# An attention and ternary-FFN kernel: stores of o on ScalarE's queue, Wv loaded before the first keys, and three steps of the attention half reordered

## The diff under test

Five edits, all in the attention half:

1. Every store of o is issued by ScalarE. Those of batch 0 of a group come after pT_hi of batch 1; those of batch 1 after the next group's first exponent (even groups) or right after o itself (odd groups). The loads of o in the second half wait on counts of the stores that wrote their rows.
2. The load of Wv is issued before that of the first keys.
3. shift is made by two one-column tensor_scalar steps instead of one two-column scalar_tensor_tensor, with a count each, and a normalisation waits for its own column.
4. In odd groups the two normalisations follow the exponent of batch 0 instead of leading it.
5. The second sum of weights of a group moves on VectorE: in even groups behind pT_lo of batch 1 and the statistics of x, in odd groups behind pT_lo and the first qT_lo of the next stage.

```diff
@@ block.sync
-            def store_o(g, u):
-                eng.wait_ge(o_ok[u], g + 1)
-                eng.dma_start(o_b[2 * g + u, :, :], ob[:, u, :]).then_inc(o_out[u], 16)
...
+            eng.dma_start(raw(4), wvT).then_inc(pw_in[4], 16)
             load_k(0, 0)
-            eng.dma_start(raw(4), wvT).then_inc(pw_in[4], 16)
...
             load_w(4)
-            store_o(0, 0)
             load_v(1, 1)
-            store_o(0, 1)
...
             def load_o(i, u):
+                last = (2 * P * (i + 1) - 1) // TQ
+                for n in range(2):
+                    eng.wait_ge(o_out[n], 16 * ((last + 2 - n) // 2))
                 eng.wait_ge(ot_mm[u], i)
...
@@ block.scalar
             def normalise(n, u):
-                act.wait_ge(shift_ok, n - 1)
+                act.wait_ge(shift_ok, 2 * n - 3 + u)
...
                 o(g, 0)
                 pt(g, 1)
+                store_o(g, 0)
...
             def odd(s, ks=()):
                 g = 2 * s + 1
+                exp(g, 0)
+                store_o(g - 1, 1)
                 if s < SUPER - 1:
                     normalise(g + 2, 0)
                     normalise(g + 2, 1)
-                exp(g, 0)
                 v(g, 1)
...
                     sign_w(ks[0])
+                store_o(g, 0)
                 if s < SUPER - 1:
                     qk(s + 1, 0)
                 else:
-                    store_o(g, 0)
                     oT_high(0, 1)
                 o(g, 1)
-                if s == SUPER - 1:
-                    store_o(g, 1)
+                store_o(g, 1)
@@ block.vector
             def scale_shift(n):
                 inverse(n)
-                V.scalar_tensor_tensor(out=shift[:, :], in0=mv[:, :, 0], scalar=-1.0, in1=rstd[:, :],
-                                       op0=ALU.mult, op1=ALU.mult).then_inc(shift_ok, 1)
+                for u in range(2):
+                    V.tensor_scalar(shift[:, u:u + 1], rstd[:, u:u + 1], mv[:, u, 0:1], -1.0, ALU.mult, ALU.mult).then_inc(shift_ok, 1)
...
-                if ws:
-                    magnitudes(ws[1])
                 pt(g, 1)
                 if s < SUPER - 1:
                     stats(g + 3)
+                if ws:
+                    magnitudes(ws[1])
                 v(g + 1, 0)
...
-                if ws:
-                    magnitudes(ws[1])
                 pt(g, 1)
                 if s < SUPER - 1:
                     qk(s + 1, 0)
+                if ws:
+                    magnitudes(ws[1])
```

More of the change, by code:

```diff
@@ L296, in _ @@
             load_k(2, 1)
-            store_o(1, 0)
             load_v(2, 1)
-            store_o(1, 1)
             load_k(3, 0)
@@ L309, in _ @@
             load_w(10)
-            store_o(2, 0)
             load_v(3, 1)
-            store_o(2, 1)
             load_k(4, 0)
@@ L319, in _ @@
             load_k(4, 1)
-            store_o(3, 0)
             load_v(4, 1)
-            store_o(3, 1)
             load_k(5, 0)
@@ L330, in _ @@
             load_k(5, 1)
-            store_o(4, 0)
             load_v(5, 1)
-            store_o(4, 1)
             load_w(15)
@@ L337, in _ @@
             load_k(6, 1)
-            store_o(5, 0)
             load_w(16)
             load_v(6, 1)
-            store_o(5, 1)
             load_k(7, 0)
@@ L351, in _ @@
             load_k(7, 1)
-            store_o(6, 0)
             load_v(7, 1)
-            store_o(6, 1)
             load_w(20)
@@ L370, in _ @@
             for u in range(2):
-                eng.wait_ge(o_out[u], 16 * (GROUPS - 1))
                 load_o(0, u)
@@ L386, in _ @@
             for u in range(2):
-                eng.wait_ge(o_out[u], 16 * GROUPS)
                 load_o(PAIRS - 1, u)
```

## The program it belongs to

```python
def reference(x, ctx, g_xattn, g_ffn, wq, wk, wv, wo, w1, w2, w3):   # x (16,112,512), ctx (16,375,512)
    h = layernorm(x)
    q, k_new, v_new = h @ wq.T, h @ wk.T, h @ wv.T
    k, v = concat([ctx, k_new], 1), concat([ctx, v_new], 1)           # 375 + 112 keys
    o = softmax(q @ k.T / sqrt(512)) @ v
    x = x + tanh(g_xattn) * (o @ wo.T)
    h = layernorm(x)                                                  # BitNet feed-forward, hidden 1408
    a = silu(bitlinear(h, w1)) * bitlinear(h, w3)
    return x + tanh(g_ffn) * bitlinear(a, w2)
    # bitlinear: activations rounded to 8 bits per row, weights to {-1, 0, 1} by their mean magnitude
```

## The kernel as it stood

| | |
|---|---|
| median of 3 runs | 392.09 us (389.92 to 394.12) |
| profiled execution | 390.8 us, its span 388.8 us |
| granted TensorE clock | 1.0 throughout |
| TensorE / VectorE / ScalarE / GpSimd busy | 97% / 60% / 53% / 54% |
| waits of the SyncE queue for stores of o | 9.7 us |

### Its profile

One profiled execution on the slowest core, in us unless ns is written; L12 is line 12 of the kernel. 1 busy time (PEld: TensorE's weight loads), 2 busy tenths in 40 slices (PEclk: granted clock), 3 DMA queues, 4 the chain that ended last, 5 costly groups with the idle time before them and its releaser, 6 DMA issues.

```text
span 388.8 us, 5776 instructions
## 1 busy us (share of the span) xinstructions
PE 378.6 (97%) x1916; PEld 278.3 (72%) x1927; DVE 232.3 (60%) x480; ACT 206.5 (53%) x318; POOL 210.7 (54%) x155
## 2 busy tenths in 40 slices
PE   6999999999999999999999999999999999999996
PEld 5898867898878897778887778888664444444454
DVE  5796475344645322543112433678899788989875
ACT  3544454325453367575556454465754765564653
POOL 4448999881699953699845790002232244244121
PEclk9999999999999999999999999999999999999999
DMA  6956796874677851674865486657323344645532
GB/s 208 350 222 208 281 280 214 280 255 151 181 237 264 286 193 42 227 239 125 292 209 212 145 278 214 215 210 259 54 35 76 83 80 105 108 99 109 117 100 81
DMA packets 44412, 71.20 MB, mean 183 GB/s; under 512 B 27364, under 2 KB 27620, under 8 KB 44132
## 3 DMA queue, kind: packets, MB, share of 16 engines
q1 hardware_dynamic: 44132, 70.43, 58.8%
q10 hardware_dynamic: 256, 0.46, 0.3%
HBM read 57.38 MB, written 7.34 MB: 166 GB/s over the span
## 4 chain that ended last, share of the span: by engine, by line
PE 67%; POOL 12%; DVE 8%; DMA 6%; ACT 3%; issue 3%; SPq 0%; DVEq 0%; ACTq 0%; POOLq 0%
PE bank L1225 57%; POOL v_lo L467 5%; PE bank L1465 4%; POOL kT_lo L453 3%; POOL v_hi L465 2%; DVE hid L1095 2%; DMA ffn_raw<-wffn 2%; DMA vraw<-ctx 2%; PE bank L1333 2%; POOL kT_hi L451 1%; DMA wraw<-wqT 1%; DVE wk_lo L897 1%; PE bank L1315 1%; PE bank L1235 1%; ACT hid L754 1%
## 5 line engine op out<-in xcount | busy, mean ns | idle before, releaser
L1225 PE MATMUL bank<-ffn_ternary,xqT 128*128 128x512 bf16 (+1 forms) x330 | 68.6, 361 | 1.1 <-DVE hid L1095 0.8
L1225 PEld LDWEIGHTS bank<-ffn_ternary,xqT 128*128 128x128 bf16 x336 | 32.2, 98 | 37.2 <-issue 4.6
L467 POOL TENSOR_TENSOR v_lo<-vraw,v_hi 125x1536 fp32r<-125x1536 f32 x16 | 56.1, 3507 | 1.3
L496 POOL TENSOR_SCALAR hq<-hid 128x768 bf16<-128x768 f32 (+1 forms) x26 | 19.9, 777 | 59.9 <-ACT hid L760 59.9
L453 POOL TENSOR_TENSOR kT_lo<-kraw,kT_hi 128x1500 fp32r<-128x1500 f32 x16 | 50.2, 3137 | 1.3
L754 ACT ACTIVATE hid<-bank,xdq 128x512 f32<-128x512 f32 (+1 forms) x42 | 25.9, 642 | 31.7 <-PE bank L1225 31.5
L451 POOL TENSOR_SCALAR kT_hi<-kraw 128x1500 fp32r<-128x1500 f32 x16 | 23.1, 1445 | 33.5 <-PE bank L1225 30.1
L465 POOL TENSOR_SCALAR v_hi<-vraw 125x1536 fp32r<-125x1536 f32 x16 | 23.7, 1482 | 18.3 <-PE bank L1225 8.2
L485 POOL TENSOR_SCALAR xc<-xc,xmul 128x512 f32<-128x512 f32 x14 | 9.7, 692 | 42.7 <-DVE xmul L1089 42.7
L1465 PE MATMUL bank<-ffn_ternary,hqT 128*128 128x512 bf16 x138 | 32.2, 379 | 0.3
L1095 DVE SCALAR_TENSOR_TENSOR hid<-bank,xdq,hid 128x512 f32<-128x512 f32 (+1 forms) x42 | 28.6, 699 | 5.1 <-ACT hid L754 5.0
(11 more groups left out here) (162 smaller groups left out, 934.3 us busy)
## 6 DMA issues: line engine op xcount, KB each, us to landing
ffn_raw<-wffn SPq DMA_DIRECT2D x24, 704.0 KB, 5.3
vraw<-ctx SPq DMA_DIRECT2D x16, 768.0 KB, 4.7
kraw<-ctxT SPq DMA_DIRECT2D x16, 750.0 KB, 5.5
ot<-o_dram SPq DMA_DIRECT2D x14, 256.0 KB, 3.1
x<-x SPq DMA_DIRECT2D x7, 512.0 KB, 4.6
out<-yb SPq DMA_DIRECT2D x13, 256.0 KB, 2.2
xb<-x SPq DMA_DIRECT2D x14, 224.0 KB, 4.9
o_dram<-ob SPq DMA_DIRECT2D x14, 224.0 KB, 4.9
```

Source lines behind the costliest of these rows:

```text
L467: eng.tensor_tensor(vv[LO][0:CK, u, 0:3, :], vraw[0:CK, :, :], fr(vv[HI][0:CK, u, 0:3, :]), ALU.subtract).then_inc(v_split[u], 1)
L496: eng.tensor_scalar(hq[:, u, a], hid[:, u, a], -MAGIC, 1.0, ALU.add, ALU.mult).then_inc(hq_ok[u], 1)
L1225: ins = nc.tensor.matmul(dst, a, b, start=(n == 0), stop=(n == len(pairs) - 1))
```

## Measured

Run time went up by 0.62%.

The changed kernel takes 394.21 us (median of 22 runs, 392.33 to 397.74) against 391.13 for the kernel before (22 runs, 389.92 to 395.53). The ratio is **1.0062** [1.0041, 1.0082]: slower by 0.6%, where 0.2% faster was forecast. It is inside the 1% that the prediction called hard to tell from no change, but with 22 runs on each side it is not no change, and the median lies above the upper end of the forecast range, 393.9. The profiled execution took 392.61 us with a span of 390.5, against 390.8 and 388.8: 1.7 us more in the span, 0.1 around it.

The account below looks back on a forecast made before the run. TensorE, busy 97%, was taken as the bound, leaving only its idle time to gain. Terms -0.36 (exponent), -0.43 (stores) and zeros gave -0.8 us: 391.3 from the 392.09 median, range 388.8 to 393.9.

Parts of the forecast that it names:

- Exponent first, -0.36: Odd groups, prob's transposes near 172 us: the exponent, ready up to 1.5 us earlier, removes TensorE's stall, gaining 0.36 us.
- The cover named for v_hi and pT_lo: Odd groups, behind the earlier exponent: ScalarE's outputs come about 1 us later, within 1.97 us of room; cost nothing.
- Stores, -0.43: Stores of o leaving the SyncE queue: an FFN weight arrives sooner, removing TensorE's stall at 192.99, gaining 0.43 us.
- Without it the weight is there at least 0.47 us sooner: SyncE queue at 182.83: without the store's issue, the FFN weight lands at least 0.47 us sooner, more than the 0.43 lost.
- Sums moved, 0: Moved sums of weights: the 0.49 us stall at 51.06 goes but returns at 60.60; later keys are covered; net 0.
- Cost 0; it would show only beyond 9 us: Odd groups: later keys starve GpSimd about 3 us near 77, covered by its 9.34 us wait for TensorE; cost 0.
- shift in steps, 0: VectorE's shift: two small steps cost 0.1 to 0.2 us more work, may save up to 1.3; taken as 0.
- Wv first, 0: Start of the kernel: keys land some 3.6 us later, Wv some 2.5 earlier; taken as 0, with -0.2 and +1.0 kept.
- the lock bites back: Rival, at the start: wk_lo holds GpSimd's kT_lo, which holds wv_lo; net +0.2 us (392.3) or +1.0 (393.1); chance 0.24.
- +1.0 case: Start: kT_lo, pushed back by wk_lo, delays wv_lo's end to 27.5, moving the GpSimd chain about +1.0 us.
- a stall between 22 and 28 us: Profile after, TensorE's timeline at the start: a stall there was named as a sign that the forecast was wrong.
- the GpSimd operations all ran undelayed in this trace: Start, Wv ahead of the keys: the row given for taking 0, while keeping -0.2 and +1.0 us.

## Review

### Why the prediction was wrong, point by point

- **Exponent first, -0.36: right where it was looked for**, wrong as a gain. The stall before prob's transposes near 172 is gone in all kernels with the edit. But alone it is taken back at 193.86. The cover named for v_hi and pT_lo held: no stall there.
- **Stores, -0.43: wrong in the changed kernel.** The step that failed is "Without it the weight is there at least 0.47 us sooner", which leaves out how long the transfer takes. In the changed kernel the slab load near 184 is issued directly behind the keys' load, as the chain shows:

```profile
181.44 3.15 POOL kT_lo L436
...
184.60 0.33 SPq L241
...
184.98 7.15 DMA ffn_raw<-wffn
```

  Both are released by GpSimd's kT_lo, so no store had to be in front for it to be late, and its transfer took 7.15 us (6.87 in the earlier trace rows), queued behind the keys' 750 KB. The stall stays at 0.75 - 0.21 = 0.54 us by starts. With the stores alone on ScalarE the stall was gone: from the issue of the keys to the rounding it took 6.57 us there, 7.55 in the changed kernel, 7.73 before, and 8.38 with Wv at its old place. So the step holds or fails with a transfer time that differs between profiles by more than the 0.43 us at stake. A term was missing besides: 0.2 to 0.3 us around the span, which the prediction held constant at 2.0.
- **Sums moved, 0: wrong, and the first of the two steps that turned the sign.** The step that failed is "Cost 0; it would show only beyond 9 us". The prediction followed the late keys to GpSimd ("starves about 3 us near 77": 3.50 us at 80.00) and stopped there, since GpSimd had 9.34 us of slack. The second consumer was not followed: the same queue carries the next slab, whose sum is an instruction of VectorE in front of kT_lo. Lost: 0.67 us at 94.28, and by the same route over ScalarE's rounding 0.38 at 156.33. SyncE's own wait for the sums rose with it, from 31.4 us before:

```profile
SPq L251 <- DVE wabs L920: 44.7, 10, 6.7
```

- **shift in steps, 0: right as a bound in this change, wrong as a judgement.** Beside the moved sums it saves a 3.10 us hold, which was not weighed with it.
- **Wv first, 0: wrong.** The rival "the lock bites back" had the mechanism, its +1.0 case (wv_lo ending at 27.5) is what happened: 27.68, and TensorE reached 61.50 instead of 60.60. The prediction's own sign of being wrong, a stall between 22 and 28 us, is there too: 1.05 us of idle time up to 28.19. The forecast took 0 because "the GpSimd operations all ran undelayed in this trace"; that was an accident of 0.09 us, for in three kernels with the same start GpSimd is held (4.12 us with the stores alone). Its account of the path was off in one link: the values were released by GpSimd's own v_lo, which follows wv_lo directly, and not by the sum of weights. In runs the cost is 0.41% alone, 0.40% in the changed kernel (1.0062 to 1.0022) and 0.56% without the odd sums (1.0055 to 0.9999), 1.6 to 2.2 us; alone it is clear of 1, and the three agree. That the 0.90 us at 61.50 are Wv's is not shown: the eight kernels that start as before does get there between 59.77 and 62.50, four of the six with Wv first between 61.32 and 61.59. What can be seen is wv_lo itself: it ends at 25.57 to 27.06 in those eight, and at 26.89 to 29.01 with Wv first.
- **The median against the profile, not in the prediction.** The profile shows 1.7 us, the medians 3.1. Two things fill most of the gap. Of the runs with Wv first, 27 of 71 had a clock dip; of those of all other kernels, before included, 32 of 243. In the changed kernel those runs have a median of 395.10 us and the rest 392.98. The 107 runs of before without dips in the four sets have a median of 391.13, so that 1.85 us are left: 1.6 in the span (390.6 against 389.0) and 0.2 around it. The forecast's level was off besides: it started from 392.09, the median of 3 runs, where 22 runs gave 391.13.

What stays open: by which stall the Wv cost comes about, and how much of it is clock, since each kernel has one profile and only one of them caught a dip (without the odd sum the spans are 389.0 with Wv first and 388.9 with the keys first, though the ratios differ by 0.56%); which run dips; the size of the odd sum's cost in the median; and why stores on ScalarE add time outside the span.

### What to carry to other kernels

Slack of the engine that a late transfer feeds first is not the end of the walk: follow every later entry of the same queue to its consumer, and look at what stands behind that consumer in its engine's order. Where two engines exclude each other, an edit that shifts one of them by a microsecond can turn who waits, so a duration from the trace before holds only for the order of issue in that trace. Which comes first can hang on 0.1 us, and then one profile says little about the next execution. And count the steps that guard others: shift in two steps saved nothing beside the earlier exponent and about 0.5% beside the moved sums.

### What the runs showed of the hardware that was not expected

- GpSimd can be the one that is held: kT_lo 3.98 us beside a wk_lo of VectorE in the changed kernel and 4.12 with the stores alone, 3.13 without; and its one-input kT_hi 2.09 us instead of 1.45 beside VectorE's wk_lo, in the kernel with Wv alone:

```profile
21.55 2.09 POOL L451 TENSOR_SCALAR kT_hi<-kraw 128x1500 fp32r<-128x1500 f32 x1 [8.57 <-DMA kraw<-ctxT]
```

- A two-input step of 2 columns took from 0.16 to 3.10 us on VectorE (0.16 at 137.57 before, 3.10 at 82.01 beside GpSimd's kT_lo); two one-column steps of one SBUF tensor with a scalar operand took 0.33 or 0.34 together wherever they stood.
- After 2.61 us without work the granted clock was 0.57 over the following 4 us (Wv alone); in two other profiles, with stalls of 2.21 and 2.38 us near 61, the clock stayed at 1.0.
- Stores issued by ScalarE instead of SyncE add 0.2 us in the median and 0.3 in the least value to what lies outside the span (2.18 against 1.95, 2.08 against 1.75); no row of the trace shows where.
